# A Mamba block inside a decoder kernel: gate products placed inside the scan, the norm factor applied behind the output product, the first output product ahead of the last turn

## What was changed

The gate products of element 0 stay where they were; those of element b + 1 are made behind the last segment product of element b, with their sigmoid (ScalarE) and silu (VectorE). The turns of gated element b - 1 come between them and the y products of element b. The norm factor no longer multiplies the gated values: it is applied, as a factor per token, where the output product is added to X, and norm_w is multiplied into W_out by GpSimd, eight 128 x 512 products placed ahead of its D*x products. The output product of element 0 is made ahead of the turns of element 3. The unused products (`keep_clock`, two ahead of the first y products and eight ahead of the turns) go. dt*x is written in place over x, behind GpSimd's D*x. In what is cut from the diff, norm_w moves from the row constants (it was 1024 of them, on all partitions) to the column constants (8 columns), and a semaphore is declared.

```diff
...
@@ -206,7 +206,6 @@
         conv = part(38, CB, T)
         zsil = part(48, B, DI)
         sig = part(56, 4, D)
-        dtx = part(0, B, DI)
         xD = part(9, B, DI)
         seg = part(27, 4, 4 * P)
         decay = part(31, 4, 4 * P)
@@ -214,6 +213,7 @@
         gated = part(48, B, DI)
         gT = part(38, DI // P, T)
         xtok = part(60, B, DI)
+        dtx = xtok
         sqj = part(36, DI)
 
 
...
@@ -382,16 +382,18 @@
         plan2 = turn_plan("a0") + [(("o0", b), "dve") for b in range(B)] + turn_plan("n1")
         plan2 += [(("xbc", m), "act") for m in range(CB)]
         plan2 += [(("dt", b), "dve") for b in range(B)]
-        plan2 += [(("z", b, f), "dve") for b in range(B) for f in range(2)]
+        plan2 += [(("z", 0, f), "dve") for f in range(2)]
         plan2 += [(("xt", b, f), "act") for b in range(B) for f in range(2)]
         plan2 += [(("gt", b), "dve") for b in range(B)]
         SEG = [(b, q) for b in range(B) for q in range(4)]
         for n, (b, q) in enumerate(SEG):
             plan2 += [(("seg", b, q), "act")]
             if n % 4 == 3:
+                plan2 += [(("z", b + 1, f), "dve") for f in range(2) if b < B - 1]
+                plan2 += [(("gturn", b - 1, f), "act") for f in range(2) if b]
                 plan2 += [(("y", b, 0), "dve"), (("y", b, 1), "dve")]
-        plan2 += [(("gturn", b, f), "act") for b in range(B) for f in range(2)]
-        plan2 += [(("mo", b), "dve") for b in range(B)]
+        plan2 += [(("mo", 0), "dve")] + [(("gturn", B - 1, f), "act") for f in range(2)]
+        plan2 += [(("mo", b), "dve") for b in range(1, B)]
         plan2 += turn_plan("n2") + [(("gate0", b), "dve") for b in range(B)]
         plan2 += [("rank", "dve", 0), ("oneT", "act", 1), ("slot_row", "dve", 2)]
         tiles2 = Tiles(s2, plan2)
@@ -699,6 +701,10 @@
                 .then_inc(pad_zero, 1)
 
 
+            pool.wait_ge(wB_loaded, 48)
+            for k in range(DI // P):
+                pool.tensor_tensor(w_out[:, k], w_out[:, k], col("norm_w", k).to_broadcast([P, D]), ALU.mult)\
+                    .then_inc(w_out_scaled, 1)
             pool.wait_ge(rows_loaded, 16)
             for b in range(B):
                 tiles2.wait_read(pool, ("xt", b, 1))
@@ -858,36 +864,49 @@
             act.wait_ge(dt_in, 2)
             act.activation(dts[:, 4], dts[:, 3], ACT.Ln).then_inc(dt_step_act, 1)
             act.activation(rinv[:, 0], row("a_log"), ACT.Exp).then_inc(dt_step_act, 1)
-            for n, (b, f) in enumerate([(b, f) for b in range(B) for f in range(2)]):
-                tiles2.wait_ready(act, ("z", b, f))
-                if n >= 4:
-                    tiles2.wait_read(act, ("z", (n - 4) // 2, (n - 4) % 2))
-                else:
-                    act.wait_ge(conv_ready, CB)
-                act.activation(sig[:, n % 4], ps[:, tiles2.bank(("z", b, f))], ACT.Sigmoid).then_inc(z_sig, 1)
+            def gate_sigmoid(b):
+                for f in range(2):
+                    n = 2 * b + f
+                    tiles2.wait_ready(act, ("z", b, f))
+                    if n >= 4:
+                        tiles2.wait_read(act, ("z", b - 2, f))
+                    else:
+                        act.wait_ge(conv_ready, CB)
+                    act.activation(sig[:, n % 4], ps[:, tiles2.bank(("z", b, f))], ACT.Sigmoid).then_inc(z_sig, 1)
+
+            gate_sigmoid(0)
             for b in range(B):
                 for f in range(2):
                     tiles2.wait_ready(act, ("xt", b, f))
                     act.activation(xtok[:, b, f * 512:(f + 1) * 512], ps[:, tiles2.bank(("xt", b, f))],
                                    ACT.Copy).then_inc(tiles2.read["act"], 1)
+            def gated_turned(b):
+                for f in range(2):
+                    tiles2.wait_ready(act, ("gturn", b, f))
+                    act.activation(gT[:, 4 * f:4 * f + 4, b * P:(b + 1) * P],
+                                   ps[:, tiles2.bank(("gturn", b, f))].rearrange("p (k t) -> p k t", k=4),
+                                   ACT.Copy).then_inc(tiles2.read["act"], 1)
+
+            def squares(b):
+                act.wait_ge(gated_ready, b + 1)
+                step(act.activation(sqj, gated[:, b], ACT.Square, accum_out=small[:, 4, b:b + 1]))
+
             for n, (b, q) in enumerate(SEG):
                 tiles2.wait_ready(act, ("seg", b, q))
                 if n >= 4:
                     tiles2.wait_ready(act, ("y", b - 1, 1))
                 act.activation(decay[:, n % 4], ps[:, tiles2.bank(("seg", b, q))], ACT.Exp)\
                    .then_inc(tiles2.read["act"], 1)
-            for b in range(B):
-                act.wait_ge(gated_ready, b + 1)
-                step(act.activation(sqj, gated[:, b], ACT.Square, accum_out=small[:, 4, b:b + 1]))
+                if q == 3 and b < B - 1:
+                    gate_sigmoid(b + 1)
+                if b and q == 3:
+                    gated_turned(b - 1)
+                    squares(b - 1)
+            gated_turned(B - 1)
+            squares(B - 1)
             act.sem_inc(sq_ready, 1)
             act.wait_ge(dt_in, 3)
             act.activation(small[:, 6], small[:, 5], ACT.Sqrt).then_inc(sq_ready, 1)
-            for b in range(B):
-                for f in range(2):
-                    tiles2.wait_ready(act, ("gturn", b, f))
-                    act.activation(gT[:, 4 * f:4 * f + 4, b * P:(b + 1) * P],
-                                   ps[:, tiles2.bank(("gturn", b, f))].rearrange("p (k t) -> p k t", k=4),
-                                   ACT.Copy).then_inc(tiles2.read["act"], 1)
             norm_turned(tiles2, 2, xnT)
             tiles2.wait_ready(act, "oneT")
             act.activation(onehotT, ps[0:E, tiles2.bank("oneT")], ACT.Copy).then_inc(tiles2.read["act"], 1)
@@ -1064,7 +1083,7 @@
                     step(ins)
                     normalize(n, part)
 
-            def add_output(tiles, st, n, bias=None):
+            def add_output(tiles, st, n, bias=None, factor=None):
 
                 if bias is not None:
                     for b in range(B):
@@ -1073,7 +1092,11 @@
                 for part, own in enumerate(norm_parts(n)):
                     for b in own:
                         tiles.wait_ready(dve, (st, b))
-                        ins = dve.tensor_tensor(X[:, b], ps[:, tiles.bank((st, b))], X[:, b], ALU.add)
+                        if factor is None:
+                            ins = dve.tensor_tensor(X[:, b], ps[:, tiles.bank((st, b))], X[:, b], ALU.add)
+                        else:
+                            ins = dve.scalar_tensor_tensor(X[:, b], ps[:, tiles.bank((st, b))], factor[:, b:b + 1], X[:, b],
+                                                           ALU.mult, ALU.add)
                         ins.then_inc(tiles.read["dve"], 1)
                         if b > own.start:
                             tiles.wait_read(dve, (st, b - 1))
@@ -1231,10 +1254,14 @@
                 ins = dve.scalar_tensor_tensor(dts[:, 9, b * H:(b + 1) * H], dts[:, 8, b * H:(b + 1) * H], -1.0,
                                                rinv[:, 0], ALU.mult, ALU.mult)
             step(ins)
-            for n, (b, f) in enumerate([(b, f) for b in range(B) for f in range(2)]):
-                dve.wait_ge(z_sig, n + 1)
-                dve.tensor_tensor(zsil[:, b, f * 512:(f + 1) * 512], ps[:, tiles2.bank(("z", b, f))],
-                                  sig[:, n % 4], ALU.mult).then_inc(tiles2.read["dve"], 1)
+            def gate_silu(b):
+                for f in range(2):
+                    n = 2 * b + f
+                    dve.wait_ge(z_sig, n + 1)
+                    dve.tensor_tensor(zsil[:, b, f * 512:(f + 1) * 512], ps[:, tiles2.bank(("z", b, f))],
+                                      sig[:, n % 4], ALU.mult).then_inc(tiles2.read["dve"], 1)
+
+            gate_silu(0)
             def segments(n):
 
                 b, q = SEG[n]
@@ -1256,6 +1283,7 @@
 
             def dt_x(b):
                 tiles2.wait_read(dve, ("xt", b, 1))
+                dve.wait_ge(xD_ready, b + 1)
                 dve.tensor_tensor(dtx[:, b].rearrange("p (h d) -> p h d", h=H),
                                   xtok[:, b].rearrange("p (h d) -> p h d", h=H),
                                   dts[:, 8, b * H:(b + 1) * H].unsqueeze(2).to_broadcast([P, H, HD]),
@@ -1275,8 +1303,8 @@
                     if b < B - 1:
                         segments((b + 1) * 4 + q)
                 if b < B - 1:
+                    gate_silu(b + 1)
                     dt_x(b + 1)
-                dve.wait_ge(xD_ready, b + 1)
                 for f in range(2):
                     o = slice(f * 512, (f + 1) * 512)
                     tiles2.wait_ready(dve, ("y", b, f))
@@ -1288,10 +1316,7 @@
             dve.tensor_scalar(small[:, 5], small[:, 4], 1.0 / DI, EPS, ALU.mult, ALU.add).then_inc(dt_in, 1)
             dve.wait_ge(sq_ready, 2)
             rsqrt(small[:, 5], small[:, 6], small[:, 7])
```

(54 more changed lines are left out.)

## The program it belongs to

```python
x = x + mamba(layernorm(x))

def mamba(u):                                   # 4 elements x 128 tokens x 512
    z, xBC, dt = split(u @ W_in.T)              # 1024, 1024 + 2*128, 16 heads
    xBC = silu(conv4(xBC) + conv_b)             # causal, per channel
    x, Bm, Cm = split(xBC)
    dt = softplus(dt + dt_bias)
    A = -exp(A_log)
    # one chunk of 128 tokens, so within the chunk, per head h:
    # y[i] = sum_{j<=i} (C_i . B_j) exp(cs_i - cs_j) dt_j x_j,  cs = cumsum(dt*A)
    y = ssd(x, dt, A, Bm, Cm) + D_param * x
    g = y * silu(z)
    g = g * rsqrt(mean(g * g) + 1e-5) * norm_w  # over 1024 channels
    return g @ W_out.T                          # 1024 -> 512
```

## Where the time went without the edit

| | |
|---|---|
| time, median of 3 runs | 1542.38 us (1540.1 to 1545.76) |
| the profiled execution | 1535.04 us, span 1533.0 us, mean granted TensorE clock 0.979 |
| busy: TensorE / its weight load / VectorE / ScalarE / GpSimd | 95% / 71% / 50% / 38% / 14% of the span |
| chain that ended last, by engine | PE 80%, DVE 8%, ACT 4%, issue 2%, DMA 2%, POOL 2% |

### Its profile

How to read it: one execution, slowest core, us unless ns; L and a number is a source line. 1 busy time by engine, 2 the same in 40 slices (tenths; PEclk the granted TensorE clock), 3 DMA queues, 4 the chain that set the end, 5 groups by cost and what they waited for, 6 DMA issues and landing times.

```text
span 1533.0 us, 26614 instructions
## 1 busy us (share of the span) xinstructions
PE 1460.0 (95%) x10402; PEld 1096.1 (71%) x10402; DVE 771.8 (50%) x1212; ACT 584.6 (38%) x1096; POOL 216.7 (14%) x368
## 2 busy tenths in 40 slices
PE   7999999999999999999999999999999999897898
PEld 4878688876888678875445847999999946444576
DVE  6234554455444554445484834555555544627522
ACT  4134543444344543445334312444444413424211
POOL 4311231115111231110002001000000101203101
PEclk9999999999999999999999899999999999999899
DMA  6151310113010311115200052899999740120085
GB/s 235 28 207 29 111 49 22 29 55 104 22 27 24 113 51 24 25 27 212 77 1 0 9 218 91 342 352 343 352 340 352 267 192 1 70 96 1 28 292 182
DMA packets 46794, 191.63 MB, mean 125 GB/s; under 512 B 8040, under 2 KB 8168, under 8 KB 31344
## 3 DMA queue, kind: packets, MB, share of 16 engines
q1 hardware_dynamic: 45424, 186.13, 33.7%
q0 software_dynamic: 1280, 4.20, 0.8%
HBM read 158.31 MB, written 15.20 MB: 113 GB/s over the span
## 4 chain that ended last, share of the span: by engine, by line
PE 80%; DVE 8%; ACT 4%; issue 2%; DMA 2%; POOL 2%; SPq 2%; DVEq 0%; ACTq 0%; POOLq 0%
PE ps L1628 11%; PE ps L1901 10%; PE ps L1630 10%; PE ps L1629 10%; PE ps L1600 8%; PE ps L1592 7%; PE ps L1674 6%; PE ps L1665 6%; PE ps L1685 3%; PE ps L2045 2%; POOL arena L722 2%; ACT probs L787 1%; PE ps L2055 1%; DMA arena<-tokens_at 1%; SPq L501 1%
## 5 line engine op out<-in xcount | busy, mean ns | idle before, releaser
L1120 DVE TENSOR_REDUCE negmax<-ps 128x1 f32<-128x1024 f32 x128 | 151.4, 1221 | 85.4 <-PE ps L1665 85.2
L1901 PEld LDWEIGHTS ps<-arena,w1q 128*128 128x128 f32 x1408 | 162.2, 192 | 3.3 <-issue 0.8
L1901 PE MATMUL ps<-arena,w1q 128*128 128x128 f32 x1408 | 162.6, 275 | 0.0
L1674 PEld LDWEIGHTS ps<-ident,probs 128*128 128x128 f32 x1024 | 116.1, 142 | 61.7 <-issue 53.6
L1628 PE MATMUL ps<-w_hi,ctx_hi 128*128 128x256 f32 x512 | 150.6, 294 | 3.9 <-DVE V L1112 3.1
L1128 DVE COPY probsT<-ps 128x512 f32<-128x512 f32 x128 | 87.9, 687 | 116.9 <-PE ps L1674 116.9
L1629 PE MATMUL ps<-w_lo,ctx_hi 128*128 128x256 f32 x512 | 144.7, 283 | 0.0
L1630 PE MATMUL ps<-w_hi,ctx_lo 128*128 128x256 f32 x512 | 144.4, 282 | 0.0
L1421 DVE TENSOR_TENSOR w_lo<-arena,w_hi 128x2048 fp32r<-128x2048 f32 x44 | 100.9, 2293 | 86.4 <-ACT w_hi L903 86.4
L787 ACT ACTIVATE probs<-ps,negmax 128x1024 f32<-128x1024 f32 x128 | 141.6, 1120 | 1.8 <-PE ps L1674 1.8
L1674 PE MATMUL ps<-ident,probs 128*128 128x128 f32 x1024 | 139.7, 280 | 2.6 <-DVE probsT L1128 1.5
(11 more groups left out here) (252 smaller groups left out, 2389.8 us busy)
## 6 DMA issues: line engine op xcount, KB each, us to landing
w1q<-in_w SPq DMA_DIRECT2D x44, 1026.0 KB, 7.3
arena<-in_w SPq DMA_DIRECT2D x44, 1024.0 KB, 9.4
ctx_raw<-in_ctxT SPq DMA_DIRECT2D x16, 1024.0 KB, 4.9
K_rows<-K_tile SPq DMA_DIRECT2D x256, 64.0 KB, 2.0
tokens_at<-zeros SPq DMA_DIRECT2D x24, 256.0 KB, 3.4
arena<-in_wg SPq DMA_DIRECT2D x11, 512.0 KB, 4.1
arena<-in_wu SPq DMA_DIRECT2D x11, 512.0 KB, 5.2
arena<-in_wd SPq DMA_DIRECT2D x11, 512.0 KB, 6.5
```

Of the source, the lines that this page charges most:

```text
L1120: ins = dve.tensor_reduce(negmax[:, i % 2, 1 + c:2 + c], ps[:, 2 * c:2 * c + 2], AX.XY, ALU.max)
L1674: ins = pe.transpose(ps[:, 4 + q % 2, (c % 4) * P:(c % 4 + 1) * P], probs[:, c * P:(c + 1) * P], ident[:])
L1901: ins = pe.matmul(ps[:, q % 2, m * P:(m + 1) * P], w1q[q][:, k * FQ + m * P:k * FQ + (m + 1) * P], xg[:, k], start=(k == 0), stop=(k == KD ...
```

## A guess before measuring

The prediction took TensorE to set the end between the last conv channel and the second layernorm; -10.8 us (gap) + 4.5 us (contention) = -6.3 us gave 1536 us, between 1528 and 1543.

## Timing with the edit

About level: a run takes 0.38% less time than it did.

The changed kernel takes 1536.77 us (median of 20 runs, 1527.21 to 1541.52) against 1542.47 us (1535.37 to 1547.21): ratio 0.9962, 95% interval 0.9948 to 0.9976, some 5.7 us less.

What follows compares the result with a forecast made beforehand.

Steps and rivals of the forecast that it cites:

- The gate products: Three elements' gate products, 20.6 us, go into the scan: first segments start about 20.4 us earlier, scan ends about 877 us as before.
- The gap behind the scan: Between last scan product and output products: 11.9 us go, one turn of 1.1 us stays, saving 10.8 us.
- GpSimd's products: Eight GpSimd products, 10.7 us, right behind the memset in the layernorm chain: contention with VectorE taken as 4.5 us.
- 43 us for the latter: In the scan, from first y products at about 834 us to the scan's end at about 877 us: 43 us.
- a low clock in the gate products: Ahead of the first y products: second gate products partly at the lower clock (mean 0.60), first y products at about 834 us.
- the risk that it named: Strongest way to the other side, layernorm and scan: time 1545 us; slower by over 0.5% had chance 0.07.
- the first half: In the layernorm: contention with GpSimd's products costs 6 us and TensorE's clock falls behind it.
- the second half: In the interleaved scan: the clock falls again at each new wait on ScalarE's extra table loads; no separate size given.

## Looking back

### Why the prediction was right in its sum, and not in its terms

The prediction said 1536 us, 6.3 us less; measured were 1536.8 us, 5.7 us less. Its sum was: the gate products move into the scan and give nothing; the gap behind the scan goes, -10.8 us; GpSimd's new products (norm_w into W_out) cost 4.5 us. The first and the last of these terms failed, and the total was met by luck, as they missed in opposite directions.

**The gap behind the scan.** Right. Between the last y product and the output products the kernel before waited 11.7 us: last sums, ScalarE's squares and square root, norm, first turns. With the factor applied behind the output product and three of four turns inside the scan, the first output product follows at once and 0.9 us of turns remain: -11.0 us from the scan's end to the first turn of the next layernorm. With this part of the change alone, the gate products ahead of the scan again, the gap went too, and the kernel took 1538.6 us, ratio 0.9984 (0.9964 to 1.0004): GpSimd's products cost 6.4 us of it there.

**The gate products.** Wrong: put at zero together with the three turns that go into the scan, worth 6.0 us in the changed kernel. The first segment came 20.4 us earlier after the convolution, as predicted (28.35 to 7.93 us). Coming back were 2.6 us before the first y products (16.89 for 14.30 us) and 11.9 us from the first to the last (41.48 for 29.63). The prediction had 43 us for the latter, 1.5 too much; the term it had mis-sized was the former, with 21 us for 16.9. It allowed for a low clock in the gate products there, and TensorE ran them, and the scan behind them, at the full clock.

In the three other kernels with gate products in the scan (GpSimd's new products moved behind its other work, or left out, or the gate products moved alone) the same stretch took 21.0 to 21.6 us, the size that was predicted, but out of other parts. Timeline and busy time by stretch of the changed kernel (DVE L1271 writes the first four segments, POOL L711 is D*x, L1625 here the two gate products; in the last line the third number from the end is the granted clock):

```profile
823.13 8.97 DVE L1271 TENSOR_TENSOR arena<-later,dts 128x512 f32<-128x512 f32 x4
823.41 10.91 POOL L711 TENSOR_TENSOR arena<-arena,rows 128x1024 f32<-128x1024 f32 x4 [55.31 <-ACT arena L881]
832.16 1.16 PE L1839 MATMUL ps<-upper,arena 128*128 128x128 f32 x8 [1.60 <-DVE arena L1271]
833.15 7.03 PE L1625 MATMUL ps<-arena,xnT 128*128 128x512 f32 x16
833.13:835.13 2.00, 2.00 (x7) 0.98 (x6) 2.00 (x1) 1.76 (x2) 2.00 (x2) 1.00 0.00 0
```

and of the kernel without GpSimd's new products (L1267, L707, L1835 and L1621 are the same lines of code):

```profile
810.86 10.64 POOL L707 TENSOR_TENSOR arena<-arena,rows 128x1024 f32<-128x1024 f32 x4 [55.59 <-ACT arena L877]
810.98 11.06 DVE L1267 TENSOR_TENSOR arena<-later,dts 128x512 f32<-128x512 f32 x4
822.10 2.08 PE L1835 MATMUL ps<-upper,arena 128*128 128x128 f32 x8 [0.68 <-DVE arena L1267]
823.97 8.17 PE L1621 MATMUL ps<-arena,xnT 128*128 128x512 f32 x16
822.98:824.98 2.00, 2.00 (x8) 1.48 (x8) 2.00 (x3) 0.75 (x2) 0.00 (x0) 0.50 0.00 0
```

About 2.1 us of the 4.1 us between them are VectorE's: GpSimd's D*x begins 0.12 us ahead of its first segment and holds that one too (11.06 us for four), while in the changed kernel it begins 0.28 us behind and the first segment goes free (0.69 us, and 8.97 for four). The other 2.0 us are TensorE's last segment product and its gate products at half the clock (0.50 for 1.00). With GpSimd's products moved, and with the gate products moved alone, the same two parts were 2.1 us and 2.6 to 2.7. In the changed kernel the clock had been at half from 810 to 817 us, ahead of the first segment, and stood at the full level behind that; whether the one spared the other is not shown, since two of the three others had also been at half there, for 3.4 us.

So the 6.0 us are, by the traces: 3.9 us from moving the gate products alone, where TensorE fills its waits and runs the scan at the full clock (0.87 before), 4.7 us from the shorter start of the scan, less 2.6 us for three turns. With the gate products moved (dt*x in place and two unused products gone, nothing else changed) the kernel took 1537.2 us, ratio 0.9966 (0.9951 to 0.9981), though it kept the whole gap: as much by time as the whole change.

**GpSimd's products.** Right in kind and place, mis-sized: 7.1 us in the stretch up to the end of the convolution, not 4.5. Moving them behind GpSimd's other work brought the stretch up to there back to the time of the kernel before (65.2 us for 72.5) and the time to 1527.0 us, ratio 0.9912 (0.9886 to 0.9937). 4.4 us is the wait itself, 2.7 us the lower clock behind it:

```profile
768.55:770.55 2.00, 1.32 (x8) 0.81 (x8) 0.29 (x1) 1.19 (x2) 0.00 (x0) 0.67 0.00 0
770.55:772.55 2.00, 2.00 (x3) 0.96 (x4) 0.00 (x0) 0.00 (x0) 0.00 (x0) 0.50 0.00 0
```

What they cost in all is less sure. Without them the whole stage, from the attention's last write to the first expert product, was 3.2 us shorter in the trace, since the start of the scan took 4.1 us more, but the time was 8.4 us less (1528.4 us). The rest of that is open. The wait came in another way than predicted, which priced the 128 x 512 operations at 2.24 us beside GpSimd. That was itself a mean over one segment product ahead of GpSimd's start (0.68 us) and three beside it (some 2.83 us each). Here the operations on statistics were not held at all, and of five steps on 128 x 2 values four took 0.95 to 1.05 us, about one GpSimd product (1.00 us), instead of 0.17. The Trainium skill (SBUF — State Buffer, "SBUF: two separate sides") says that VectorE and GpSimd share a port pair as an exclusive lock, held for a whole instruction, which concerns VectorE operations in a two-port mode or, beside a GpSimd operation that reads SBUF, with two SBUF inputs; the trace agrees: a step of 0.16 us waits out a 1.00 us product, while the reciprocal keeps its 0.17 and the statistics their 0.68.

**Left out.** The stretch from the next layernorm's first turn to the first expert product took 32.8 us for 29.1 us with the same instructions. Busy time by stretch there, the kernel before first (the last columns are the granted clock, DMA share and GB/s):

```profile
920.00:925.00 5.00, 3.97 (x27) 3.73 (x27) 0.62 (x3) 0.60 (x1) 0.00 (x0) 0.83 0.87 362
925.00:930.00 5.00, 5.00 (x15) 3.45 (x16) 1.89 (x13) 0.00 (x0) 0.00 (x0) 0.50 0.00 0
930.00:935.00 5.00, 4.33 (x22) 2.69 (x22) 2.62 (x16) 0.59 (x1) 0.00 (x0) 0.99 0.00 0
```

and the changed kernel, whose instructions stand some 6 us earlier:

```profile
915.00:920.00 5.00, 5.00 (x28) 5.00 (x28) 0.50 (x3) 0.00 (x0) 0.00 (x0) 0.60 0.53 223
920.00:925.00 5.00, 5.00 (x13) 2.93 (x13) 1.72 (x12) 0.00 (x0) 0.00 (x0) 0.50 0.00 0
925.00:930.00 5.00, 4.33 (x16) 3.14 (x17) 2.35 (x15) 0.59 (x1) 0.00 (x0) 0.50 0.00 0
930.00:935.00 5.00, 5.00 (x13) 2.22 (x12) 2.77 (x13) 0.00 (x0) 2.05 (x2) 0.69 0.06 23
```

The clock falls to half in both, while TensorE runs the expert gate's eight-column products, and stays there for 6.8 us before (1.7 + 5.0 + 0.1, a mean of 0.83 being 1.7 of 5 us at half) and for 17.1 us after (4.0 + 5.0 + 5.0 + 3.1). What decides that is open: the kernel with GpSimd's products moved had 29.1 us, the one without them 32.8, the one with the norm part and the output order alone 31.1. It isn't shown to be an effect of the change. The prediction had no term for this stretch.

**The sum.** Main cause of the 5.7 us: two gains of TensorE time, 11.0 us of the gap and 6.0 us of better filled scan, less 7.1 us of GpSimd's products in the layernorm and 3.7 us of lower clock behind the block: -6.2 us by the trace. The prediction's -10.8 + 4.5 met it by luck: a gain of 6.0 us put at zero and costs that were 6.3 us too small cancelled. Of the risk that it named the first half came, a contention with a lower clock behind it, at 7.1 us together; the second half, waits on ScalarE's extra table loads in the scan, didn't: TensorE was busy for 40.00 of 40 us in the scan.

### What to carry to other kernels

Work that only has to be done at some time (here a weight's factor on GpSimd) is placed where VectorE has slack and TensorE has work of its own: the same eight products cost 7.1 us in a layernorm's chain of short steps and 0.5 us in the scan, although there they doubled VectorE's durations; moved there, they made the changed kernel 9.8 us faster. Independent products of TensorE belong among the dependent ones, and a scale per row can go behind the product that needs it. When stretches are added up for a forecast, each needs its own clock and its own order of starts: here the same stretch, from the first segment to the first y product, took 16.9 or 21.0 to 21.6 us, half of the difference by the clock and half by whether GpSimd's first product began 0.3 us behind VectorE's or 0.1 us ahead of it. A mean over several instructions hides the free one among them: 2.24 us was the mean of one at 0.68 and three at some 2.83.

### What the runs showed of the hardware

- Beside GpSimd products of 1.00 us, VectorE steps on 128 x 2 values took 0.95 to 1.05 us, one 0.52, instead of 0.17 (tensor_tensor, tensor_scalar); reciprocal (0.17) and bn_stats (0.68) kept their times. With both engines at products of 128 x 512 side by side, VectorE's took 1.52 instead of 0.68 us and GpSimd's 1.46 instead of 1.00. Beside GpSimd products of 128 x 1024, a VectorE product of 128 x 512 took 2.83 us instead of 0.69.
- TensorE's clock: behind 4.28 us without a product the first channel products ran at the half level (granted clock 0.50, 1.2 of 2.4 GHz): the stretch of the convolution took 44.65 us, and 41.94 without the wait. The Trainium skill (TensorE: Matmul & The Clock Gate, "What's actually happening") has the array's clock gated to half after low activity; the rows of this case agree.
- The order of two starts 0.4 us apart was worth 2.1 us: four VectorE products of 128 x 512 took 8.97 us where the first began 0.28 us ahead of GpSimd's 128 x 1024 products, and 11.06 us where it began 0.12 us behind them.
